# Linear attention inside a macaron block: half heads in blocks of their own, one product for sine and cosine, features moved through device memory

## The chip, the cores and the metric

The kernel runs on one core of a Trainium2 chip, as one program. Time is device microseconds (us) of the execution, the median of several runs. TensorE (PE) multiplies matrices, VectorE (DVE), ScalarE (ACT) and GpSimd (POOL) work elementwise, and SyncE (SP) issues transfers (DMAs). Each engine takes its own instructions in order; semaphores order the engines against each other.

## The reference, cut to what matters

Two layers, each a feed-forward, an attention and a feed-forward with residual connections, over 4 sequences of 512 tokens with 512 channels. The change is in the first layer's attention:

```python
q = (hidden_states @ Wq.T + bq)   # 16 heads of 32; k and v: 8 heads of 32
q = q * cos + _rotate_half(q) * sin          # rotate_half(x) = concat(-x2, x1), the two halves of a head
k = k * cos + _rotate_half(k) * sin
def _softmax_kernel(x, R):                   # R: 16 x 32
    x = x / jnp.maximum(jnp.sqrt(jnp.sum(x * x, -1, keepdims=True)), 1e-06)
    p = jnp.einsum('...d,ed->...e', x, R)
    return jnp.concatenate([jnp.sin(p), jnp.cos(p)], axis=-1) / math.sqrt(F)
kv  = jnp.einsum('bhsf,bhsd->bsfd', kp, v)   # per token: a sum over heads
out = jnp.einsum('bhsf,bsfd->bhsd', qp, kv)
return out.reshape(b, s, HID) @ Wo.T + bo
```

For every token, the features of the 16 query heads meet those of the 8 key heads (each used twice) of the same token. The feed-forward of this layer routes each token to one of 64 tiles and adds a spline value; that of the second layer multiplies by large matrices.

## The kernel before

**Order.** A set-up turns and splits the weights into f16 high and low parts. Then come the four sequences ("groups") of the first layer's attention, and then the second layer, two feed-forwards around an attention. The order on each engine is written out by hand. Every engine has one function for a pass of the attention: `b_tensor` (PE), `b_scalar` (ACT), `b_vector` (DVE), `b_pool` (POOL), `b_sync` (SP). `b_tensor`, `b_scalar`, `b_vector` and `b_pool` are called for i = -1, 0, 1, 2, 3. In pass i, `now` = i is the group whose scores and sums are made, `new` = i + 1 the one whose queries and keys are made, `look` = i + 2 the one whose spline step is prepared, and `back` = i - 1 the one that is already routed for the next feed-forward. So pass -1 has no `now`, pass 2 has no `look`, pass 3 no `new`.

**The sweep.** In a loop over y = 0 to 16, PE does for `now` `score(y)` (two f16 products into `SCORE_BANK`) and `weighted(y - 1)` (16 small f32 products into `SUM_BANK`), with DVE's `mask` between them. After each four of them ACT (`sums`, line 1455) and DVE (line 1631) evict the sum bank as f16 high and low parts. Woven in at fixed y are the steps of `new`: `project` (12 f16 products per block of 128 channels, at `QK_AT`), ACT's `projected` (bias and scale, line 1461), `rotate` (an f32 product with the matrix `rot`, line 1330, at `ROT_AT`), POOL's product with the cosine (line 1549), DVE's `rope` (lines 1638 and 1639: the rotated block times sine, then the sum), POOL's square (line 1552), and `length` (line 1336: an f32 product that sums the squares of each head). There are six blocks: two of keys, then four of queries; a block has four heads of 32 channels. At y = 12 to 14 `lengths`, `inverse` and `refine` make the inverse lengths.

**The tail.** After the loop, for each block z, PE's `turns(z)` spreads the inverse lengths over the channels (line 1345) and multiplies by the random matrix (line 1348), which stands twice in `k.rt`, for the sine and the cosine feature. ACT copies the spread lengths (line 1475). DVE's `angle(z)` multiplies (line 1659), adds the phase and a rounding constant (line 1663) and subtracts the whole turns (line 1664). ACT takes the sine (line 1477) and writes `f_hi` (line 1480), DVE writes `f_lo` (line 1671, `low(z)`). In between stand the values (`value(u)`), the output product (`output(u)`, `residual(u)`), the spline and norm work of `look` (DVE only, between the angles) and the routing of `back`. At the end of the tail come ACT's norm for `look` and the turning of its rows (line 1851), on which the next sweep's `project` depends.

**The features.** `score` needs them with the 32 features of a head on 32 partitions, heads behind each other, in three bands of 32 partitions (`k.ks` for keys: high, high, low; `k.qs` for queries: high, low, high). `b_spread` (line 1570) moves them there straight from `f_hi` and `f_lo`, 12 DMAs for the keys and 24 for the queries of each group, half of them on SP and half on POOL. ACT's `keys(g)` (line 1488) then regroups the keys into `k.ksg`. SP also stores the values to the DRAM tensor `values` (line 1605) and loads them back as `k.vr` in eight DMAs (line 1609), between the first and the second query spread. `score(0)` waits for all query DMAs, `weighted(0)` for `k.vr`.

Of the kernel before, what the change touches and what calls it, by code (L numbers as in the profile page):

```python
# [40 lines left out]
BIG = 1.0e30  # L41


def host_constants():
# [17 lines left out]
    headpad = (r[:, None] // 32 + 20 == np.arange(44)[None, :]).astype(np.float32)  # L62
    same = (r[:, None] % GROUP == np.arange(GROUP)[None, :]).astype(np.float32)
    phase = np.where(r % 32 < 16, np.float32(0.0), np.float32(0.25)).astype(np.float32)[:, None]
    mean64 = (r[:, None] // 64 == r[None, :] // 64).astype(np.float32) / np.float32(64)
    phase2pi = (phase * np.float32(2 * np.pi)).astype(np.float32)
# [3 lines left out]
    parts = [("ident", ident), ("had", had), ("rot", rot), ("cos", np.cos(ang)),  # L70
             ("sin", np.sin(ang)), ("key", key), ("iota", iota), ("causal", causal),
             ("pick", pick), ("headpad", headpad), ("same", same), ("phase", phase),
             ("phase2pi", phase2pi), ("mean64", mean64), ("pattern", pattern)]
# [19 lines left out]
b_v_done b_v_in b_v_out b_vr b_qk_done b_qf b_cos b_rot b_rope b_sq b_nsum b_n2 b_ln b_n b_r b_proj b_p b_spread b_y  # L93
b_reduced b_feat b_f_hi b_f_lo b_ks b_ks2 b_ksg b_qs b_qs2 b_s b_mask b_pv b_ot_hi b_ot_lo b_out b_res b_bo
# [51 lines left out]
def phase_buffers(k, v):  # L146
# [16 lines left out]
    k.spread, a = v.at(a, [24, 6 * P], F32)  # L163
# [116 lines left out]
def place(k, nc, ctx):  # L280
# [19 lines left out]
    k.rt, at = v.at(at, [P, P], F32)  # L300
# [313 lines left out]

def setup_sync(k, sp):
    s, d = k.s, k.d

    def rows_of(w):
        return w.rearrange("(r p) n -> p r n", p=P)

    def load_nat(group, pieces):

        if group >= 2:
            sp.wait_ge(s["nat_turned"], tiles_turned(group - 2))
        at = 4 * (group % 2)
        for src, n in pieces:
            sp.dma_start(k.nat[:, at:at + n, :], src).then_inc(s[f"nat_in{group % 2}"], 32 // len(pieces))
            at += n
# [8 lines left out]
    for name, n in (("L1_ffn_Wscale_ug", 32), ("L1_ffn_SU_ug", 4), ("L1_ffn_SU_dp", 16), ("L1_ffn_Wscale_dp", 4),  # L637
                    ("L0_ffn_ln_gamma", 4), ("L0_ffn_ln_beta", 4), ("L0_attn_bq", 4), ("L0_attn_bk", 2)):
        sp.dma_start(k.rt[at:at + n, :], d[name].rearrange("(b p) -> b p", p=P)).then_inc(s["param_in"], 16)
# [26 lines left out]
    for j in range(8):  # L666
        sp.dma_start(k.rt[32 * (j // 2):32 * (j // 2) + 32, 16 * j:16 * j + 16],
                     d["L0_attn_rand_matrix"].rearrange("e d -> d e")).then_inc(s["b_in"], 16)
# [56 lines left out]
def setup_tensor(k, pe):  # L725
# [11 lines left out]
    pe.wait_ge(s["param_in"], 208)  # L737
    pe.transpose(k.ps[:, 5, 0:VECTORS], k.rt[0:VECTORS, :], k.c["ident"][0:VECTORS, 0:VECTORS]).then_inc(s["vec_turned"], 1)
# [4 lines left out]
    for g in range(W0_GROUPS):  # L743
        pe.wait_ge(s[f"nat_in{g % 2}"], 32 * (g // 2 + 1))
# [5 lines left out]
    def turned(n, r):  # L750
        i, g = n // 3, n % 3
        if r == 0:
            if g < 2:
                group = W0_GROUPS + 2 * i + g
                pe.wait_ge(s[f"nat_in{group % 2}"], 32 * (group // 2 + 1))
# [168 lines left out]
def setup_vector(k, V):  # L924
# [8 lines left out]
    e.wait_ge(s["param_in"], 208)  # L933
# [8 lines left out]
    e.tensor_tensor(k.wscale[:, 0:FB], k.wscale[:, 0:FB], k.wscale[:, FB:2 * FB], ALU.mult).then_inc(s["up_scale"], 1)  # L942
    e.tensor_scalar(k.su_ug, k.su_ug, float(HID) ** -0.5, None, ALU.mult).then_inc(s["up_scale"], 1)
# [258 lines left out]
SUM_BANK = 5  # L1202
PROJ_BANK = (2, 3)
ROT_BANK = 4
# [6 lines left out]
LAST_BANK, LAST_KEY = (2, 3), 4  # L1211
QK_AT = (0, 1, 3, 4, 6, 7)
ROT_AT = (2, 3, 5, 6, 8, 9)
# [65 lines left out]
def b_tensor(k, pe, i):  # L1279
# [38 lines left out]
    def project(t):  # L1318
        if t == 0:
            pe.wait_ge(s["n_lo"], 2 + KC * (new + 1))  # L1320
        if t >= 2:
            pe.wait_ge(s["b_qf"], 6 * new + t - 1)
# [1609 lines left out]
```

## Time and profile before

| | |
|---|---|
| median of 3 runs | 2294.91 us (2294.13 to 2296.39) |
| the profiled execution, its own time | 2296.02 us |
| its span, first to last instruction | 2294.2 us |
| mean granted PE clock (share of full) | 0.923 |
| PE, DVE, ACT, POOL busy | 2006.6, 1268.6, 726.7, 258.7 us |
| linear attention (passes i = -1 to 3) | 229.7 to 675.7 us |
| one issue of `b_spread` on POOL / on SP | 0.533 / 0.597 us |
| one issue of the `vr` loads, on SP | 0.486 us |

The profile is of one execution. Busy time doesn't say what an engine waits for; the rows below therefore include timelines. A row of a timeline has the start, the length, the engine, the line of the kernel, the operation, what it writes and reads, how many were merged (x), and in brackets the idle time before it with the one who ended it. PE's f32 products appear as two records each.

### The profile page before, as it was taken

To read this page: it belongs to the slowest core of one execution; us is meant where nothing else is said; L and a number is where in the kernel's file an instruction comes from. 1 tells how busy PE (TensorE), PEld (TensorE's weight loads), DVE (VectorE), ACT (ScalarE), POOL (GpSimd) and SP (SyncE) were. 2 spreads that over 40 slices of the span, in tenths; PEclk is the share of its full clock that TensorE was granted. 3 is DMA by queue.
4 is the path that set the end of the run, shared out by engine and by line. 5 is a ranking of instruction groups with operands and counts; after the bars stand their busy time and mean duration, and the time that the engine had idled before them with its cause. 6 is when DMAs were issued, how large, how long until landed. Compare 5 with 4: busy or idle time off the path is not lost. (4 is left out here: it accounts for less than half of the span.)

```text
span 2294.2 us, 29080 instructions
## 1 busy us (share of the span) xinstructions
PE 2006.6 (87%) x11854; PEld 944.4 (41%) x11854; DVE 1268.6 (55%) x2323; ACT 726.7 (32%) x1131; POOL 258.7 (11%) x236
## 2 busy tenths in 40 slices
PE   4784868887862999999999999989998999999998
PEld 3442333333332444444444444444444444444443
DVE  5777457576566554545574356626574456533322
ACT  4562132332412222232253223522343234412211
POOL 3630222312200000001000100001000100000000
PEclk7986778988865999999999999999999999999999
DMA  7224030211322222221111111111111111122321
GB/s 259 92 74 172 0 60 17 44 43 18 58 77 75 83 92 92 100 75 38 47 65 37 57 45 56 56 55 37 38 65 37 65 53 50 56 101 101 116 102 58
DMA packets 87680, 158.71 MB, mean 69 GB/s; under 512 B 44342, under 2 KB 51324, under 8 KB 82812
## 3 DMA queue, kind: packets, MB, share of 16 engines
q1 hardware_dynamic: 85244, 152.14, 20.3%
q0 software_dynamic: 2304, 4.72, 0.9%
q8 instruction: 94, 1.54, 0.3%
q14 instruction: 38, 0.31, 0.0%
HBM read 128.52 MB, written 18.87 MB: 64 GB/s over the span
## 5 line engine op out<-in xcount | busy, mean ns | idle before, releaser
L1184 PE MATMUL ps<-arena 128*128 128x512 f16 (+1 forms) x4512 | 1015.5, 380 | 22.6 <-DVE arena L1989 12.9
L1184 PEld LDWEIGHTS ps<-arena 128*128 128x128 f16 x4512 | 435.3, 99 | 543.2 <-issue 48.3
L1934 PE MATMUL ps<-arena 128*128 128x512 f16 x1536 | 349.0, 383 | 29.5 <-DVE arena L1980 16.3
L1934 PEld LDWEIGHTS ps<-arena 128*128 128x128 f16 x1536 | 147.4, 98 | 207.4 <-issue 29.4
L1989 DVE SCALAR_TENSOR_TENSOR arena<-arena,ps 128x512 f32<-128x512 f32 x128 | 87.9, 686 | 210.0 <-ACT arena L1956 209.3
L1956 ACT ACTIVATE arena<-ps,arena 128x512 f32<-128x512 f32 x128 | 87.6, 684 | 362.1 <-PE ps L1184 362.0
L2541 ACT ACTIVATE arena<-ps 128x1024 f32<-128x1024 f32 (+3 forms) x128 | 90.1, 704 | 254.5 <-PE ps L2450 254.5
L2646 DVE CAST arena<-arena 128x1024 f16<-128x1024 f32 (+3 forms) x128 | 66.2, 517 | 150.5 <-ACT arena L2541 148.5
L2612 DVE TENSOR_REDUCE arena<-ps 128x2 f32<-128x256 f32 (+3 forms) x128 | 99.6, 819 | 65.1 <-PE ps L2394 65.1
L2017 DVE SCALAR_TENSOR_TENSOR arena<-ps,arena 128x512 f32<-128x512 f32 x64 | 44.0, 687 | 139.6 <-PE ps L1934 139.4
L1998 DVE SCALAR_TENSOR_TENSOR arena<-ps,arena 128x512 f32<-128x512 f32 x128 | 95.7, 748 | 39.2 <-PE ps L1184 39.1
L2648 DVE TENSOR_TENSOR arena<-arena 128x1024 f16<-128x1024 f32 (+3 forms) x128 | 111.4, 870 | 4.4
L2592 POOL TENSOR_TENSOR arena<-arena 128x512 f16<-128x512 f32 x32 | 37.1, 1159 | 643.6 <-ACT arena L2519 643.6
L1980 DVE TENSOR_TENSOR arena<-arena 128x512 f16<-128x512 f32 x128 | 90.8, 710 | 4.0 <-ACT arena L1948 4.0
L1948 ACT ACTIVATE arena<-arena 128x512 f16<-128x512 f32 x128 | 79.7, 623 | 17.5 <-DVE arena L1998 17.5
L2596 POOL TENSOR_TENSOR arena<-arena 128x512 f32<-128x512 f32 x16 | 19.0, 1186 | 581.5 <-DVE arena L2659 581.5
L1851 PE MATMUL ps<-arena 128*128 128x128 f32 x192 | 33.5, 334 | 55.1 <-ACT arena L2066 55.1
L1623 DVE TENSOR_TENSOR arena<-ps,arena 128x256 f32<-128x256 f32 x128 | 47.9, 418 | 58.7 <-PE ps L1299 58.2
L2448 PE MATMUL ps<-arena 32*128 32x512 f16 (+3 forms) x768 | 72.9, 293 | 0.0
L731 PE MATMUL ps<-arena 128*128 128x128 f32 x240 | 45.9, 337 | 30.3 <-DVE arena L968 17.5
L2516 ACT ACTIVATE arena<-ps 128x512 f32<-128x512 f32 x32 | 19.1, 597 | 166.7 <-PE ps L1184 166.7
L1312 PE MATMUL ps<-arena 128*32 128x64 f32 x1024 | 42.1, 294 | 28.5 <-DVE arena L1623 14.5
(268 smaller groups left out, 2436.2 us busy)
## 6 DMA issues: line engine op xcount, KB each, us to landing
arena<-wug_dram SPq DMA_DIRECT2D x128, 512.0 KB, 3.3
arena<-wd_hi_dram SPq DMA_DIRECT2D x16, 1024.0 KB, 5.0
arena<-wd_lo_dram SPq DMA_DIRECT2D x16, 1024.0 KB, 7.2
wug_dram<-arena SPq DMA_DIRECT2D x4, 2048.0 KB, 15.1
arena<-arena SPq DMA_DIRECT2D x72, 64.0 KB, 2.9
arena<-arena POOLq DMA_DIRECT2D x72, 64.0 KB, 2.7
arena<-_attn_hidden_states_dram SPq DMA_DIRECT2D x4, 1024.0 KB, 11.8
arena<-in_L_ffn_W_up_dram SPq DMA_DIRECT2D x8, 512.0 KB, 4.8
```

Source lines behind the costliest of these rows:

```text
L1184: ins = pe.matmul(out, left[a](c), right[b](c), start=(at == 0), stop=(at == 3 * n - 1))
L1934: ins = pe.matmul(k.ps[:, bank, :], act[x][:, slot, cols], wd[y][:, f, :], start=(f == 0 and m == 0), stop=(f == 7 and m == 2))
L1948: e.activation(k.act_hi[:, g % ACT_SLOTS, :], k.prod[:, g % 2, :], ACT.Copy).then_inc(s["f_hi"], 1)
L1956: e.activation(k.th[:, g % 2, :], k.ps[:, GATE_BANK, :], ACT.Tanh, scale=k.wscale[:, FB + a:FB + a + 1])\
L1980: e.tensor_tensor(k.act_lo[:, g % ACT_SLOTS, :], k.prod[:, g % 2, :], k.act_hi[:, g % ACT_SLOTS, :], ALU.subtract)\
L1989: e.scalar_tensor_tensor(out=th, in0=th, scalar=1.0, in1=k.ps[:, GATE_BANK, :], op0=ALU.add, op1=ALU.mult)\
L1998: e.scalar_tensor_tensor(out=k.prod[:, g % 2, :], in0=k.ps[:, UP_HALF_BANK, :], scalar=k.wscale[:, a:a + 1], in1=th, op0=ALU.mult, op1=ALU ...
L2448: pe.matmul(k.ps[:, bank, queries], x[rows, 4 + b, keys], y[rows, b, queries], start=False, stop=False)
L2541: e.activation(k.p32[:, t % 2, :, queries], k.ps[:, 0:2, queries], ACT.Exp, scale=SCORE).then_inc(s["c_exp"], 1)
L2612: e.tensor_reduce(k.mx[:, u, 4 * b + 2 * j:4 * b + 2 * j + 2], k.ps[:, bank:bank + 2, 0:(u + 1) * P], AXX, ALU.max).then_inc(s["c_max"], 1)
L2646: e.tensor_copy(k.p_hi[:, t % 2, :, queries], k.p32[:, t % 2, :, queries]).then_inc(s["c_p_hi"], 1)
L2648: e.tensor_tensor(k.p_lo[:, t % 2, :, queries], k.p32[:, t % 2, :, queries], k.p_hi[:, t % 2, :, queries], ALU.subtract).then_inc(s["c_p_l ...
```

## The change

Every head is cut into its two halves of 16 channels, and a block now holds one half of eight heads: the blocks come in pairs (first halves, second halves). Rotating is then a matter of adding or subtracting the partner block. The product with `rot` goes, and so does ACT's `projected`: DVE's `rope` takes the block from PSUM, adds the bias and multiplies by cosine and by sine (with the scale folded into the tables), and POOL subtracts or adds the partner. The random matrix gives the 16 angles of a head once, as a sum over the two half blocks; sine and cosine are then two blocks made from the same angles, with the phase a constant. `turned(0)` and `turned(1)` stand in the sweep at `TURN_AT`, `turned(2)` in the tail; three spreads in place of six. The sum bank is doubled (4 and 5). The features are stored to a DRAM tensor `feat` and loaded back into their bands, high parts by SP, low parts by POOL; POOL takes the eight `vr` loads. ACT makes the features 3 and 4 before `keys(0)`. Weights and biases are loaded in the new order of channels, by more and smaller DMAs.

```diff
-SUM_BANK = 5
+SUM_BANK = (4, 5)
 PROJ_BANK = (2, 3)
-ROT_BANK = 4
-ROT_AT = (2, 3, 5, 6, 8, 9)
+TURN_AT = (14, 15)
...
 def load_nat(group, pieces):
-    load_nat(0, [(rows_of(d["L0_attn_Wq"])[:, 0:2], 2), (rows_of(d["L0_attn_Wq"])[:, 2:4], 2)])
-    load_nat(1, [(rows_of(d["L0_attn_Wk"]), 2), (rows_of(d["L0_attn_Wv"]), 2)])
+    load_nat(0, [(halves_of(d["L0_attn_Wq"], z), 1) for z in range(4)])
+    load_nat(1, [(halves_of(d["L0_attn_Wk"], z), 1) for z in range(2)] + [(rows_of(d["L0_attn_Wv"]), 2)])
...
     def weighted(y):
-        if y % 4 == 0 and y:
-            pe.wait_ge(s["b_ot_lo"], TPC * now + y // 4)
+        if y % 4 == 0 and y >= 8:
+            pe.wait_ge(s["b_ot_lo"], TPC * now + y // 4 - 1)
...
-    def rotate(z):
-        pe.wait_ge(s["b_qf"], 6 * new + z + 1)
-        need(pe, s["b_rope"], 6 * new + z)
-        pe.matmul(k.ps[:, ROT_BANK, :], k.c["rot"], k.qf[:, z, :], start=True, stop=True).then_inc(s["b_rot"], 1)
...
+    def turned(a):
+        pe.wait_ge(s["b_rot"], 6 * new + 2 * a + 2)
+        if a == 0:
+            pe.wait_ge(s["b_rope"], 6 * (new + 1))
+        else:
+            need(pe, s["b_y"], 3 * new + a - 1)
+        for half in range(2):
+            ins = pe.matmul(k.ps[:, PROJ_BANK[a % 2], :], k.rt[:, half, :], k.qr[:, 2 * a + half, :], start=(half == 0),
+                            stop=(half == 1))
+        ins.then_inc(s["b_proj"], 1)
+    def spread(a):
+        if a == 0:
+            pe.wait_ge(s["b_r"], new + 1)
+            if now is not None:
+                pe.wait_ge(s["b_ot_lo"], TPC * now + 3)
+        need(pe, s["b_spread"], 3 * new + a)
+        pe.matmul(k.ps[:, WIDE_BANK, :], k.spread[:, a * P:(a + 1) * P], k.r2, start=True, stop=True).then_inc(s["b_p"], 1)
...
 (ACT, the tail)
-    for z in range(4):
-        turns(z)
+    spread(0)
+    feature(0)
+    spread(1)
+    feature(1)
+    feature(2)
+    spread(2)
+    feature(3)
+    feature(4)
     keys(0)
     keys(1)
-    turns(4)
+    feature(5)
     keys(2)
     keys(3)
-    turns(5)
...
 (POOL)
+        for a in range(3):
+            e.wait_ge(s["b_rope"], 6 * new + 2 * a + 2)
+            for half, op in enumerate((ALU.subtract, ALU.add)):
+                z = 2 * a + half
+                e.tensor_tensor(k.qr[:, z, :], k.qr[:, z, :], k.qf[:, 2 * a + 1 - half, :], op).then_inc(s["b_rot"], 1)
+            for z in (2 * a, 2 * a + 1):
+                e.wait_ge(s["b_rot"], 6 * new + z + 1)
+                need(e, s["b_nsum"], 6 * new + z - 1)
+                e.tensor_tensor(k.q2[:, z % 2, :], k.qr[:, z, :], k.qr[:, z, :], ALU.mult).then_inc(s["b_sq"], 1)
+        b_low_spread(k, e, new)
...
+def b_store(k, eng, part, z, sem):
+    f = (k.f_hi, k.f_lo)[part]
+    eng.dma_start(k.d["feat"][part, z // 2][:, z % 2], f[:, z, :]).then_inc(sem, 16)
+def b_load(k, eng, part, a, rows, sem):
+    stack, heads = (k.ks, slice(0, 8)) if a == 0 else (k.qs, slice(8 * a - 8, 8 * a))
+    eng.dma_start(stack[32 * rows:32 * rows + 32, heads, :], k.d["feat"][part, a].rearrange("h s e t -> (s e) h t"))\
+        .then_inc(sem, 16)
+def b_low_spread(k, e, i):
+    s, scratch = k.s, k.d["values"]
+    need(e, s["b_qs2"], 32 * i)
+    for a in range(3):
+        for z in (2 * a, 2 * a + 1):
+            e.wait_ge(s["b_f_lo"], 6 * i + z + 1)
+            b_store(k, e, 1, z, s["b_lo_out"])
...
+        if a == 1:
+            need(e, s["b_s"], PAIRS * i)
+            need(e, s["b_pv"], PAIRS * i)
+            e.wait_ge(s["b_v_out"], 16 * (i + 1))
+            for h in range(8):
+                e.dma_start(k.vr[GROUP * h:GROUP * h + GROUP], scratch[:, 32 * h:32 * h + 32]
+                            .rearrange("(g t) d -> t g d", t=GROUP)).then_inc(s["b_vr"], 16)
+        e.wait_ge(s["b_lo_out"], 96 * i + 32 * (a + 1))
+        b_load(k, e, 1, a, 1 if a else 2, s["b_qs2" if a else "b_ks2"])
...
 def b_sync(k, sp, i):
+    need(sp, s["b_qs"], 64 * i)
+    for a in range(3):
+        for z in (2 * a, 2 * a + 1):
+            sp.wait_ge(s["b_f_hi"], 6 * i + z + 1)
+            b_store(k, sp, 0, z, s["b_hi_out"])
...
+        sp.wait_ge(s["b_hi_out"], 96 * i + 32 * (a + 1))
+        for rows in ((0, 2) if a else (0, 1)):
+            b_load(k, sp, 0, a, rows, s["b_qs" if a else "b_ks"])
+        if a == 0:
+            sp.wait_ge(s["b_v_in"], TPC * (i + 1))
+            need(sp, s["b_vr"], 128 * i)
+            sp.dma_start(scratch.rearrange("(u p) n -> p u n", p=P), k.v0).then_inc(s["b_v_out"], 16)
...
     def rope(z):
+        e.wait_ge(s["b_qk_done"], 6 * new + z + 1)
+        bias = k.bqk[:, ORDER[z]:ORDER[z] + 1]
+        for to, table in ((k.qr, "cos"), (k.qf, "sin")):
+            ins = e.scalar_tensor_tensor(out=to[:, z, :], in0=k.ps[:, PROJ_BANK[z % 2], :], scalar=bias, in1=k.c[table],
+                                         op0=ALU.add, op1=ALU.mult)
+        ins.then_inc(s["b_rope"], 1)
...
     def angle(z):
+        a, half = z // 2, z % 2
+        ang, turns = k.ang[:, half, :], k.turns[:, a % 2, :]
+        if half == 0:
+            e.wait_ge(s["b_proj"], 3 * new + a + 1)
+            e.wait_ge(s["b_spread"], 3 * new + a + 1)
+            e.scalar_tensor_tensor(out=turns, in0=k.ps[:, PROJ_BANK[a % 2], :], scalar=float(1 / (2 * np.pi)), in1=turns,
+                                   op0=ALU.mult, op1=ALU.mult).then_inc(s["b_y"], 1)
+            e.wait_ge(s["b_y"], 3 * new + a + 1)
         need(e, s["b_f_lo"], 6 * new + z - 1)
-        V.link(e.tensor_scalar(ang, turns, k.c["phase"], ROUND, ALU.add, ALU.add))
+        V.link(e.tensor_scalar(ang, turns, PHASE[half], ROUND, ALU.add, ALU.add))
```

## Rows read from the trace of the kernel before

**Rows 1.** The page, part 1: busy us of each engine, share of the span, instructions.
```profile
PE 2006.6 (87%) x11854; PEld 944.4 (41%) x11854; DVE 1268.6 (55%) x2323; ACT 726.7 (32%) x1131; POOL 258.7 (11%) x236
```

**Rows 2.** Stretches: length, busy PE, PEld, DVE, ACT, POOL; clock, DMA share, GB/s.
```profile
319.10:374.90 55.80, 47.67 (x412) 21.54 (x412) 32.51 (x75) 7.75 (x13) 13.06 (x12) 0.91 0.01 1
374.90:418.20 43.30, 35.50 (x140) 17.02 (x137) 31.75 (x61) 23.33 (x34) 13.78 (x22) 0.87 0.43 79
...
479.40:531.90 52.50, 43.33 (x189) 23.14 (x185) 36.86 (x69) 27.40 (x40) 13.77 (x22) 0.83 0.36 66
...
591.80:633.20 41.40, 37.41 (x172) 18.91 (x168) 23.80 (x37) 21.56 (x30) 13.76 (x22) 0.87 0.49 83
633.20:675.70 42.50, 24.58 (x338) 14.84 (x337) 33.37 (x83) 9.62 (x17) 0.00 (x0) 0.62 0.02 6
675.70:2294.20 1618.50, 1511.29 (x8843) 688.65 (x8843) 824.51 (x1413) 480.40 (x748) 80.08 (x68) 0.97 0.20 68
```

**Rows 3.** Groups of instructions from 229 to 693 us, shapes apart.
```profile
L1330 PE MATMUL ps<-arena 128*128 128x512 f32 x48 | 30.7, 727 | 15.0 <-DVE arena L1639 15.0
...
L1659 DVE SCALAR_TENSOR_TENSOR arena<-ps,arena 128x512 f32<-128x512 f32 x24 | 16.5, 688 | 20.1 <-PE ps L1348 11.3 <-ACT arena L1475 8.8
...
L1663 DVE TENSOR_SCALAR arena<-arena 128x512 f32<-128x512 f32 x24 | 11.7, 488 | 0.9
```

**Rows 4.** PE in order of time, passes i = -1 and i = 0: start, length, idle before.
```profile
261.46 2.05 PE L1330 MATMUL ps<-arena 128*128 128x512 f32 x2 [3.23 <-DVE arena L1639]
...
319.12 0.38 PE L1299 MATMUL ps<-arena 96*128 96x256 f16 x2 [0.56 <-DMA arena<-arena]
...
344.74 1.02 PE L1330 MATMUL ps<-arena 128*128 128x512 f32 x2
...
356.67 0.67 PE L1312 MATMUL ps<-arena 128*32 128x64 f32 x16 [2.08 <-DVE arena L1631]
...
369.60 0.67 PE L1312 MATMUL ps<-arena 128*32 128x64 f32 x16 [2.35 <-DVE arena L1631]
```

**Rows 5.** DVE in order of time, the tails of i = -1 and i = 0.
```profile
299.92 0.69 DVE L1659 SCALAR_TENSOR_TENSOR arena<-ps,arena 128x512 f32<-128x512 f32 x1
...
377.70 0.69 DVE L1659 SCALAR_TENSOR_TENSOR arena<-ps,arena 128x512 f32<-128x512 f32 x1 [1.33 <-PE ps L1348]
...
399.69 0.69 DVE L1659 SCALAR_TENSOR_TENSOR arena<-ps,arena 128x512 f32<-128x512 f32 x1
...
405.52 0.69 DVE L1659 SCALAR_TENSOR_TENSOR arena<-ps,arena 128x512 f32<-128x512 f32 x1 [1.75 <-ACT arena L1475]
```

**Rows 6.** ACT in order of time, the tail of i = 0.
```profile
376.08 0.60 ACT L1475 ACTIVATE arena<-ps 128x512 f32<-128x512 f32 x1 [0.43 <-PE ps L1345]
...
402.95 1.99 ACT L1488 ACTIVATE arena<-arena 96x1024 f16<-96x1024 f16 x2
...
408.25 0.63 ACT L1480 ACTIVATE arena<-arena 128x512 f16<-128x512 f32 x1
```

**Rows 7.** POOL in order of time, the end of the tail of i = -1.
```profile
310.38 3.18 POOL L1570 DMA_DIRECT2D arena<-arena  x6 [6.98 <-DVE arena L1671]
```

**Rows 8.** The DMA issues of three lines, durations in ns, and time to landing.
```profile
L1570 SPq DMA_DIRECT2D arena<-arena x72: 585/597/1509, 289.2 to 627.9; - x72
L1570 POOL DMA_DIRECT2D arena<-arena x72: 533/533/702, 289.8 to 627.5; - x72
...
L1609 SPq DMA_DIRECT2D arena<-values_dram x32: 308/486/487, 307.4 to 624.2; - x32
...
DMA to landing us min/median/max: 2.7/3.9/5.2
...
DMA to landing us min/median/max: 3.1/3.1/3.2
```

**Rows 9.** The first loads on SP, and PE's first turns.
```profile
8.37 0.47 SPq L627 DMA_DIRECT2D arena<-in_L_attn_Wk_dram  x1
...
12.84 6.21 PE L731 MATMUL ps<-arena 128*128 128x128 f32 x32
```

More of the change, by code:

```diff
@@ L612, in tiles_turned, with nat_loaded @@
     return 4 * (W0_GROUPS + 3 * (g // 2) + g % 2 + 1)
+def nat_loaded(group):
+    return 32 * (group // 2 + 1) + (32, 16)[group % 2]
 def setup_sync(k, sp):
@@ L665, in setup_sync @@
     sp.wait_ge(s["rt_zeroed"], 1)
-    for j in range(8):
-        sp.dma_start(k.rt[32 * (j // 2):32 * (j // 2) + 32, 16 * j:16 * j + 16],
-                     d["L0_attn_rand_matrix"].rearrange("e d -> d e")).then_inc(s["b_in"], 16)
+    for h in range(8):
+        for half in range(2):
+            sp.dma_start(k.rt[16 * h:16 * h + 16, half, 16 * h:16 * h + 16],
+                         d["L0_attn_rand_matrix"].rearrange("e d -> d e")[16 * half:16 * half + 16])\
+                .then_inc(s["b_in"], 16)
     store_down(3)
@@ L1406, in b_tensor @@
     body = back is not None and new is not None
-    for z in range(4):
-        turns(z)
-        value(z)
-    turns(4)
+    if new is not None:
+        spread(0)
+    value(0)
+    value(1)
+    if new is not None:
+        spread(1)
+    value(2)
+    value(3)
+    if new is not None:
+        spread(2)
+        turned(2)
     output(0)
-    turns(5)
     output(1)
@@ L1468, in inverse, with spread, feature @@
         e.activation(k.nr[0:24, 1, :], k.nr[0:24, 1, :], ACT.Exp, scale=-0.5).then_inc(s["b_n"], 1)
-    def turns(z):
+    def spread(a):
         if new is None:
             return
-        e.wait_ge(s["b_p"], 6 * new + z + 1)
-        need(e, s["b_reduced"], 6 * new + z - 1)
-        e.activation(k.turns[:, z % 2, :], k.ps[:, WIDE_BANK, :], ACT.Copy).then_inc(s["b_spread"], 1)
+        e.wait_ge(s["b_p"], 3 * new + a + 1)
+        if a >= 2:
+            e.wait_ge(s["b_reduced"], 6 * new + 2 * a - 2)
+        e.activation(k.turns[:, a % 2, :], k.ps[:, WIDE_BANK, :], ACT.Copy).then_inc(s["b_spread"], 1)
+    def feature(z):
+        if new is None:
+            return
         e.wait_ge(s["b_reduced"], 6 * new + z + 1)
-        e.activation(k.ang[:, z % 2, :], k.ang[:, z % 2, :], ACT.Sin, bias=k.c["phase2pi"], scale=-float(2 * np.pi))\
-            .then_inc(s["b_feat"], 1)
+        e.activation(k.ang[:, z % 2, :], k.ang[:, z % 2, :], ACT.Sin, bias=k.c["phase"][:, z % 2:z % 2 + 1],
+                     scale=-float(2 * np.pi)).then_inc(s["b_feat"], 1)
         e.wait_ge(s["b_feat"], 6 * new + z + 1)
@@ L1496, in b_scalar @@
             sums(y // 4 - 1)
-        if new is not None:
-            if y in QK_AT:
-                projected(QK_AT.index(y))
-            if y == SPREAD_AT + 1:
-                inverse()
+        if new is not None and y == SPREAD_AT + 1:
+            inverse()
         if look is not None and y == LOOK_START + 1:
@@ L1518, in b_scalar @@
     body = back is not None and new is not None
-    for z in range(4):
-        turns(z)
+    spread(0)
+    feature(0)
+    spread(1)
+    feature(1)
+    feature(2)
+    spread(2)
+    feature(3)
+    feature(4)
     keys(0)
     keys(1)
-    turns(4)
+    feature(5)
     keys(2)
     keys(3)
-    turns(5)
     if look is not None:
@@ L1560, in b_pool @@
             e.tensor_tensor(xt, xt, k.bo, ALU.add).then_inc(s["b_bo"], 1)
-def b_spread(k, e, quarters, stack, parts, blocks, heads, sem):
-    f = (k.f_hi, k.f_lo)
-    for part in range(3):
-        for j in quarters:
-            dst = stack[32 * part:32 * part + 32].rearrange("p (b j) t -> p j b t", j=4)[:, j, heads]
-            e.dma_start(dst, f[parts[part]][32 * j:32 * j + 32, blocks, :]).then_inc(sem, 16)
-def b_keys_spread(k, e, i, quarters, ks):
-    s = k.s
-    if i == 0:
-        e.wait_ge(s["ug_out"], 16 * NCH)
-    e.wait_ge(s["b_f_lo"], 6 * i + 2)
-    need(e, s["b_ksg"], 4 * i)
-    b_spread(k, e, quarters, k.ks, (0, 0, 1), slice(0, 2), slice(0, 2), s[ks])
```

164 lines of the change are left out of this document (64 added, 100 removed).

## The prediction

> **What bounds the kernel now.** I read the page first: PE is busy for 2006.6 of 2294.2 us [rows 1]. That share says little about this change, which touches only the first attention layer and a little of the set-up. So the second view is the table of stretches [rows 2]. After 675.7 us come 1618.5 us in which PE is busy for 1511.3 at a clock of 0.97; no line of that code is touched. The linear attention lies between 229.7 and 675.7 us, 446 us, as five passes of `b_tensor`. Each pass has a sweep (the loop over y) and a tail (after the loop, when the angles are made). The sweeps of the passes i = 0, 1, 2 are PE's: 47.7 busy of 55.8 us in i = 0. In the tail of i = 0 PE is busy for 35.5 of 43.3 us, but partly at half clock, and DVE for 31.8: the tail is paced by a ring of DVE and ACT, which the timelines show.
>
> In the tail of i = 0 `angle(0)` starts on DVE at 377.70 and `angle(4)` at 399.69 [rows 5]; up to there DVE is full with the angles and the next group's scatter and norm work. `angle(5)` comes 5.83 us after `angle(4)`, after a wait for ACT, because ACT puts two `keys` copies (1.99 us) in front of the copy that it waits for [rows 5, 6]. ACT ends its last `f_hi` at 408.88 (408.25 + 0.63). From there a chain that the change doesn't touch (table load, norm, turns) leads to the next sweep: 418.2, 9.3 us later. The next sweep also waits for the features: at 319.12 PE had waited 0.56 us for a DMA [rows 4]. So compute and transfers arrive almost together today, in the tail of i = -1 at 19.2 us after `angle(4)` (299.92) [rows 2, 5]. What the change does to either path decides.
>
> **The sweep.** Every f32 product of 128x512 is two records of PE. Six rotations go in each of four passes: 48 records, 30.7 us [rows 3], 7.7 per pass. Of the six products with the random matrix (`L1348`) four move from the tail into the sweep, at y = 14 and 15. At full clock a pair of records takes 1.02 to 1.05 us [rows 4] (the ends being modelled), and these four run in a busy stretch; so 4.2 come in, and 3.5 net go out. The second sum bank ends the wait of `weighted` for the eviction of the quarter just summed: 2.08 and 2.35 us in i = 0 [rows 4]. Not all of this is gained, since in the last quarter each step still goes score, mask, sum through DVE, and POOL now makes four operations for a pair before it is done with its two `length` inputs, no fewer than before. I take 1 of the 4.4. Sum: 4.5 a sweep, 13.5 for i = 0, 1, 2. Bounds: 1 (only the net product time of a stretch that DVE mostly paces) and 8 (all of both) a sweep.
>
> In i = -1 there are no scores. The six rotations (6.2 us there, at full clock mostly) and a wait of 3.23 us for `rope` [rows 4] go; the two moved products fit in the time in which PE now waits for ACT and DVE to refine the lengths. Some of the wait comes back because lengths follow POOL: 6 us. The last sweep (i = 3) has no new group; DVE is busy for 33.4 of its 42.5 us [rows 2] and I give it 1.5.
>
> DVE's `rope` stays two operations of 0.69 us. ACT loses `projected`, which lay beside PE. These are free: DVE and ACT have 23 and 48 us idle in the sweep of i = 0 [rows 2].
>
> **The tail.** `angle(0)` no longer follows a product behind the spread: ACT's copy ended at 376.68 and DVE started at 377.70 [rows 5, 6], so 1.0 here and about 1.3 where PE is at half clock, 4.4 for four. One multiplication (0.69 us plus its gap, 0.72 [rows 3]) serves two blocks; two of the three saved lie ahead of `angle(4)`: 1.4 in the tails that DVE fills (i = -1, 0, 1) and, with the ring's wait gone, some 3.3 in i = 2, where DVE is busy for only 23.8 of 41.4 us [rows 2]. 7.5 together. From `angle(4)` to the last ACT operation it was 9.2 us (399.69 to 408.88). Now: angle 1.9 (0.69 + 0.49 + 0.69), sine and copy 1.4 (0.63 of it the copy [rows 6]), two `keys` 2.0, sine and copy 1.4, two `keys` 2.0: 8.7. 0.5 each, 2 in all. From the pass with routing (i = 1), whose chain partly follows PE and DVE, I take back 1.5.
>
> **Set-up.** Wq, Wk and the biases come in six more DMAs in front of the four loads of x, at some 0.47 us each for the large ones [rows 9]; PE starts its turns only when Wq is there (12.84). Between 0 and 2.8 us later; I take 2. The random matrix needs eight more issues much later, hidden behind a wait of SP.
>
> Sum of this, if no transfer is late: 13.5 + 6 + 1.5 + 4.4 + 7.5 + 2 - 1.5 - 2 = 31.4 us faster.
>
> **The transfers.** Now the disputed part. Before, 18 DMAs on SP and 18 on POOL per group, 64 KB each, took the features straight from buffer to buffer; the eight loads of `vr` were on SP: 0.49 us for each issue [rows 8]. Now blocks of 128 KB are stored (12) and loaded (9, at 256 KB) and the eight `vr` loads sit on POOL, ahead of the second low load, the third pair of low stores and the third low load. Each `vr` load has 512 runs of 128 bytes, a store 128 runs and a load 256 runs of 1 KB; POOL's DMAs before had 32 rows of 2 KB.
>
> Time from the start of `angle(4)`, called t: `value(3)` stands one operation of 0.69 before `angle(4)` in DVE's order, so the values can be stored at t - 0.6, and land 3.1 us later (about t + 2.7 with the hand-overs): then `vr` can begin. Then 8x, with x for one `vr` issue on POOL; then a load and a store issue, the store's landing 3.1 and the load's landing 3.9 (both from issue) [rows 8]. PE is ready for the sweep at t + 8.7 + 9.5 = t + 18.2 (9.3 after ACT's end in i = 0 and 9.5 in i = -1, its wait taken off). SP's own path is early enough: last `f_hi` at t + 6.7, store 3.1, two issues, landing 3.9: t + 14.2. `keys` are no problem: their blocks left ten microseconds earlier.
>
> POOL's path is t + 10.4 + 8.7x, if the other issues grow with x in proportion to their runs. Lower bound of x: 0.533, POOL's own row; then t + 15.0, hidden. Upper bound: cost in proportion to runs, 0.533 / 32 x 512 = 8.5 us. Between them: if POOL must wait until each has landed, 3.9 us. On SP 512 runs cost no more (0.487) than 32 rows (0.597) [rows 8], so the fixed part should prevail; but POOL isn't SP. I take x = 1.3, nearest to POOL's own row and above it. Then POOL's path ends at t + 21.7, 3.5 late, in i = -1, 0 and 2: 10.5 us. The tail of i = 1 is 52.5 us long, not 43.3 [rows 2], so it has 8 or 9 us more to hide in. The transfers are hidden up to x = 0.9 and eat the whole gain at x = 2.03 (26 us per us of x, 8.7 more above 1.85).
>
> [...] No row of this trace has a POOL DMA with many runs.
>
> DVE's `L1663`, 0.488 us where its other 128x512 f32 operations take 0.69 [rows 3], runs twice a pair beside POOL's issues. [...]
>
> **Rivals.**
> 1. x is at most 0.9: transfers hidden. -31.4 us, 2263.5. For it: SP's row. Chance 0.25.
> 2. x about 0.9 to 1.9, my forecast, 2264 to 2291. Chance 0.37.
> 3. POOL becomes the bound: x over 2.03. With x = 2.6, 26 x 1.7 + 8.7 x 0.75 - 31.4 = 19 us slower, 2314; if every `vr` load waits for the landing of the one before (3.9), 2360. For it: nothing overlaps with POOL's queue, and three later transfers stand behind the eight. Against it: POOL's last six issues of a tail took 3.18 us, 0.53 each, though the `vr` transfers kept the DMA engines busy beside them [rows 7]. Chance 0.32.
> 4. The gain in the sweeps doesn't come because DVE's masks pace them: 1 a sweep in place of 4.5, with x = 1.3: 2285. It can go with 1 or 2 and is counted in them. What is left, 0.06, is a draw, with x near the crossing.
>
> **The numbers.** The profiled execution took 2296.0 us (span 2294.2), 1.1 above the median of three runs, 2294.9. 2296.0 - 31.4 + 10.5 = 2275.1; against the median 2274. The range 2256 to 2325 reaches from hidden transfers with 2 or 3 us more from each sweep to x = 2.9. The forecast's own range is 2264 to 2291. A change of 0.2% (4.6 us) is about what the measurement can tell. Faster 0.62, within it 0.06, slower 0.32.
>
> **What would show it.** No `L1330`, 15 f32 products a pass for 24; sweeps of i = 0 and 1 near 51 and 56 us; no wait of `weighted` for the low eviction; `angle(4)` some 2.5 us nearer to the tail's start; `angle(5)` right behind `low(4)`; POOL's eight `vr` issues at about 1.3 us each; PE's first score waiting 3 to 4 us for a load of the feature tensor. If those issues are 0.5 us, there is no wait and the gain is full; if they are over 2 us, PE waits ten or more at the start of the sweeps, and at half clock afterwards. I am wrong in the sweep if DVE's idle time before the masks stays where it is while PE's doesn't shrink.

## The result, and the profile after

The change makes the kernel slower: 2338.49 us (median of four, 2331.21 to 2339.2) against 2295.52 beside it, ratio 1.0182 [1.0166, 1.0198]. Forecast were 2274 to 2275 us (the text gives both) and a range of 2256 to 2325. The profile shows rival 3: POOL's queue became the bound.

The profiled execution is the fastest of the four (2331.21, span 2329.4); the others took 2338.07 to 2339.2. From the last score product of the attention to the end it has 1614.3 us. In before and in all twelve kernels of the experiments that stretch has 1621.7 to 1623.7, so the 7 us or more that it is short here are not the change's. So stages are compared up to the last score product, which starts at 671.2 us in before and at 715.1 in after: 43.9 us later, the difference of the medians (43.0).

The page of after, part 1, against [rows 1]:

```profile
PE 1950.0 (84%) x11782; PEld 928.5 (40%) x11782; DVE 1258.2 (54%) x2312; ACT 706.0 (30%) x1095; POOL 267.1 (11%) x232
```

PE has 56.6 us less work in a span 35 us longer. The table of stretches of after, cut at the first product of each sweep and tail, with the columns of [rows 2]:

```profile
239.30:275.30 36.00, 31.91 (x120) 13.64 (x120) 19.66 (x38) 1.86 (x3) 13.85 (x12) 0.91 0.00 0
275.30:338.20 62.90, 15.74 (x74) 9.70 (x75) 27.62 (x56) 21.74 (x31) 10.91 (x17) 0.66 0.31 80
338.20:389.50 51.30, 48.40 (x408) 22.07 (x408) 32.45 (x73) 3.54 (x6) 13.90 (x12) 0.88 0.01 1
389.50:452.20 62.70, 29.83 (x126) 15.29 (x122) 30.71 (x60) 22.44 (x32) 13.92 (x21) 0.70 0.32 80
...
505.30:569.20 63.90, 34.69 (x174) 20.41 (x170) 34.98 (x66) 25.93 (x37) 13.79 (x20) 0.76 0.31 78
...
617.00:678.40 61.40, 29.83 (x175) 16.20 (x176) 21.57 (x37) 19.96 (x27) 14.29 (x21) 0.77 0.33 82
```

The sweep of i = 0 is 51.3 us for 55.8. The tails of i = 0 and 2 are 62.7 and 61.4 for 43.3 and 41.4, those of i = 1 63.9 for 52.5 [rows 2]; PE is busy for half of them. What it waits for stands in the list of PE's waits (us in total, times, longest) and, for the first tail (that of i = -1), in its timeline:

```profile
PE ps L1309 <- DMA arena<-feat_dram: 87.2, 4, 25.9
```

```profile
311.88 3.65 PE L1887 MATMUL ps<-arena 128*128 128x128 f32 x16 [20.46 <-ACT arena L2102]
...
338.20 0.58 PE L1309 MATMUL ps<-arena 96*128 96x256 f16 x2 [22.67 <-DMA arena<-feat_dram]
```

The four waits of the first score (line 1309) for a load of the feature tensor are 22.67, 22.54, 16.08 and 25.93 us; before there was one, of 0.56 [rows 4]. PE was ready at 315.5 (311.88 + 3.65). POOL's timeline says what the load was behind:

```profile
302.49 0.64 POOL L1614 DMA_DIRECT2D arena<-values_dram  x1 [3.96 <-issue]
307.24 0.65 POOL L1614 DMA_DIRECT2D arena<-values_dram  x1 [4.10 <-issue]
310.40 0.63 POOL L1614 DMA_DIRECT2D arena<-values_dram  x1 [2.51 <-issue]
...
327.20 0.64 POOL L1614 DMA_DIRECT2D arena<-values_dram  x1 [2.52 <-issue]
327.83 0.59 POOL L1593 DMA_DIRECT2D arena<-feat_dram  x1
330.54 1.22 POOL L1586 DMA_DIRECT2D feat_dram<-arena  x2 [2.13 <-issue]
334.54 0.60 POOL L1593 DMA_DIRECT2D arena<-feat_dram  x1 [2.78 <-DMA feat_dram<-arena]
```

Each `vr` issue lasts 0.64 us, but 2.5 us and more of idle time stand before it that the profile puts down to nothing ("issue"). The period is mostly 3.2 us, eight take 25.3 (302.49 to 327.83), and the next issue, a load of 256 runs, comes without any wait. The view of line 1614 has the time from issue to landing of the 32 `vr` loads:

```profile
DMA to landing us min/median/max: 2.8/3.0/4.7
```

Load by load the same view gives what POOL waits for. The first load takes 4.4 us to land (at 306.9), the second is issued at 307.24; that one lands at 310.1, the third is issued at 310.40; that lands at 314.2, the fourth is issued at 314.49. In all four tails each of the 28 issues behind a first one comes 0.30 us after the landing of the load before it. In the first tail the first load of the row seems to wait in the same way for POOL's own store before it: that lands at 302.14, the load is issued at 302.49, and the values were in memory at 300.71.

A second loss is in the set-up: the attention starts at 239.3 us and not, as in before, at 229.7.

### The profile page after: what moved, and what is told of

The parts are those of the page before. It is cut to its first block and busy times, and to the rows that moved or that the text cites. A ratio compares the mean times of both kernels' runs of the same rounds, so it can differ in the third digit from the quotient of the medians.

```text
span 2329.4 us, 28766 instructions
## 1 busy us (share of the span) xinstructions
PE 1950.0 (84%) x11782; PEld 928.5 (40%) x11782; DVE 1258.2 (54%) x2312; ACT 706.0 (30%) x1095; POOL 267.1 (11%) x232
## 2 busy tenths in 40 slices
DMA packets 76584, 164.92 MB, mean 71 GB/s; under 512 B 27750, under 2 KB 39334, under 8 KB 71846
## 3 DMA queue, kind: packets, MB, share of 16 engines
q1 hardware_dynamic: 72550, 154.69, 20.2%
q0 software_dynamic: 3904, 8.41, 1.4%
## 5 line engine op out<-in xcount | busy, mean ns | idle before, releaser
L1195 PE MATMUL ps<-arena 128*128 128x512 f16 (+1 forms) x4512 | 1005.1, 377 | 36.9 <-DVE arena L1726 15.6
L1309 PE MATMUL ps<-arena 96*128 96x256 f16 x128 | 29.0, 315 | 87.2 <-DMA arena<-feat_dram 87.2
```

Of the source, the lines that this page charges most:

```text
L1195: ins = pe.matmul(out, left[a](c), right[b](c), start=(at == 0), stop=(at == 3 * n - 1))
```

## The experiments

All were compared with runs of before on the same chip (medians 2294.3 to 2295.2). The table is worked out from the timelines of PE: start of the attention, from there to the first score product of i = 0, sum of the four sweeps and of the three tails between them (first score to last score, last score to next first), and the rest.

| kernel | us (median) | ratio to before | attention from | to first score | sweeps | tails | rest |
|---|---|---|---|---|---|---|---|
| before | 2294.91 | 1 | 229.7 | 89.4 | 204.2 | 148.0 | 1623.0 |
| after | 2338.49 | 1.0182 | 239.3 | 98.9 | 181.0 | 195.9 | 1614.3 |
| vr_on_sync | 2268.0 | 0.9878 | 237.5 | 80.2 | 184.8 | 139.9 | 1623.7 |
| setup_whole | 2334.25 | 1.0169 | 230.8 | 100.7 | 183.4 | 193.6 | 1621.7 |
| both_mended | 2260.15 | 0.985 | 230.9 | 82.1 | 183.1 | 140.1 | 1622.6 |
| one_sum_bank | 2263.69 | 0.9863 | 231.1 | 82.1 | 185.9 | 140.3 | 1623.0 |
| vr_last_on_sync | 2255.74 | 0.9829 | 232.5 | 76.6 | 189.2 | 134.2 | 1621.7 |

**1. The loads back on SP** (vr_on_sync).

```diff
 b_low_spread, a == 1:
-            for h in range(8):
-                e.dma_start(k.vr[...], ...).then_inc(s["b_vr"], 16)
 b_sync, a == 1, behind the two loads:
+            for h in range(8):
+                sp.dma_start(k.vr[...], ...).then_inc(s["b_vr"], 16)
```

> The eight vr loads go from POOL's queue to SP's, behind SP's two loads of the first query pair; all else as after. (A) POOL's queue is what is late: in the trace of after the eight loads take 25 us there in each tail and the PE then waits 20 to 22.5 us for the last feature load; with them gone the first score product should start about 4 us after the PE's last product of the tail, so 20 to 22 us a tail less, 80 to 88 us in all: 2250 to 2260, and the idle time ahead of each vr issue on SP is nil. (B) The memory or the DMA engines are what is slow (4096 runs of 128 bytes): the loads take their 25 us on SP as well, and the time stays at 2330 to 2340.

2268.0 us, ratio 0.9878 [0.9863, 0.9893]: 70.5 us less than after. The eight issues take 6.56 us on SP in the first tail, one behind the other, with the same runs and the same memory. So neither the memory nor the DMA engines set the 25 us, and (A) holds. It gives 10 to 18 us less than expected, since PE still waits 13.8 us for features, in three tails: SP's last stores now stand behind the `vr` loads, and in the first tail POOL waits 6.91 us for its last store to land.

**2. A larger `dynamic_dma_scratch_size`** (ring_twice, ring_half_more). Two numbers of the program are changed and nothing in the order of its work: this setting of the launch, and `ARENA`, the kernel's own memory, which both runs declare 1024 bytes per partition smaller.

```diff
-    nc = _bacc.Bacc("TRN2", ..., dynamic_dma_scratch_size=1024)
+    nc = _bacc.Bacc("TRN2", ..., dynamic_dma_scratch_size=2048)   # ring_half_more: 1536
```

> Nothing moved; the space that the launch sets aside for POOL's DMA descriptors is 2048 bytes per partition where it was 1024. (R) A vr load (512 runs, 32 on each of 16 DMA engines) does not fit beside the one before it, so each issue waits until the one before has landed: with twice the space three fit, eight loads take 8 to 11 us where they took 25, the wait ahead of the first score product falls by 14 to 17 us a tail, and the time by 56 to 68 us, to 2270 to 2282. (Q) POOL's own work for 512 runs takes 3.2 us whatever is under way, or (M) the memory takes it: no change, 2330 to 2340, and the period between the issues stays at 3.2 us.

> As ring_twice, with 1536 bytes per partition for POOL's descriptors, between after (1024, one vr load at a time, eight in 25.3 us, 2338.5) and ring_twice (2048, three at a time, eight from 300.48 to 312.9 us, 2280.9). [...]

ring_twice: 2280.91 us (five runs, 2268.49 to 2283.49), ratio 0.9925 [0.9901, 0.9949]. ring_half_more: 2301.12 us, 1.0032 [1.0019, 1.0044]. POOL's timeline of the first tail with 2048 bytes, and with 1536:

```profile
300.48 1.53 POOL L1614 DMA_DIRECT2D arena<-values_dram  x2 [2.15 <-DMA values_dram<-arena]
302.25 0.63 POOL L1614 DMA_DIRECT2D arena<-values_dram  x1 [0.24 <-issue]
306.23 1.88 POOL L1614 DMA_DIRECT2D arena<-values_dram  x3 [3.35 <-issue]
311.67 1.25 POOL L1614 DMA_DIRECT2D arena<-values_dram  x2 [3.57 <-issue]
312.91 0.58 POOL L1593 DMA_DIRECT2D arena<-feat_dram  x1
```

```profile
305.03 1.26 POOL L1614 DMA_DIRECT2D arena<-values_dram  x2 [4.16 <-issue]
309.33 1.25 POOL L1614 DMA_DIRECT2D arena<-values_dram  x2 [3.04 <-issue]
313.34 1.26 POOL L1614 DMA_DIRECT2D arena<-values_dram  x2 [2.76 <-issue]
314.59 0.58 POOL L1593 DMA_DIRECT2D arena<-feat_dram  x1
```

With 1024, 1536 and 2048 bytes the loads go by one, two and three, eight take 25.3, 15.9 and 12.4 us in the first tail, and PE's waits for the features are 87.2, 48.2 and 29.2 us in all. (In the last two tails of ring_twice eight take 16.7 and 16.8 us, so (R)'s 8 to 11 us were too few; its range for the whole time, 2270 to 2282, held.) So the setting bounds how many `vr` loads are under way on POOL's queue, and (Q) and (M) fall: with the same runs and the same bytes the period of 3.2 us is gone. `ARENA` can't tell 1536 from 2048, since it is the same in both. That the setting is a space for descriptors, as the expectations have it, is the author's reading; the runs show what it does to the issues. If each load takes an equal part of it, a `vr` load takes more than 512 and at most 682 bytes, an estimate from the three sizes (two don't fit in 1024, three do in 2048). (R)'s 32 runs on each of 16 engines agree with SP's queue: it has 89446 packets in vr_on_sync and 72550 in after (the page, part 3), 528 for each of the 32 loads, or 33 an engine if they are shared evenly. On POOL's queue it is 32 packets a load (3904 in after, 2880 in vr_on_sync), so there they don't count the runs. The sizes don't explain every wait. In ring_twice the third load is held for 0.24 us, and in ring_half_more the second for 0.85, until POOL's store before the row has landed (4.2 us from issue in both). With a quarter of a load's part for the store, which has 128 runs, two loads and the store would take at most 1536 bytes, so by this estimate there was room in ring_half_more.

So does another reading fall that the period of 3.2 us would allow, that DVE's operations beside the issues hold POOL up: they are the same in all three kernels, and with the larger settings up to three issues stand back to back at 0.63 us.

**3. The same bytes in more loads** (vr_in_halves), 16 loads of 256 runs on POOL, with 1024 bytes.

```diff
-                e.dma_start(k.vr[GROUP * h:GROUP * h + GROUP], ...)
+                for g in (0, 16):
+                    e.dma_start(k.vr[GROUP * h:GROUP * h + GROUP, g:g + 16], ...)
```

> After with each vr load on POOL's queue cut in two (16 loads of 256 runs, 16 descriptors on each engine, where there were 8 of 512); the same bytes, order and descriptor space. (R) Three such loads fit in the space in which one of the whole ones did, so the queue waits for the oldest of three and not for the only one: 16 loads in 14 to 18 us in place of 25, 7 to 11 us less a tail, 2295 to 2310. (Q) If POOL's work per run sets the pace, or (M) the memory does, 25 us as in after and 2330 to 2340.

2324.28 us, ratio 1.0129 [1.0113, 1.0146]: 14.2 us less than after, half of the least that (R) expected (28). From POOL's timeline:

```profile
313.26 1.68 POOL L1615 DMA_DIRECT2D arena<-values_dram  x3 [3.87 <-issue]
316.98 1.68 POOL L1615 DMA_DIRECT2D arena<-values_dram  x3 [2.03 <-issue]
320.67 1.68 POOL L1615 DMA_DIRECT2D arena<-values_dram  x3 [2.01 <-issue]
324.37 0.56 POOL L1615 DMA_DIRECT2D arena<-values_dram  x1 [2.01 <-issue]
```

Three go together, as (R) says, but POOL doesn't put in a fourth when the oldest is done. The three that are issued from 316.98 on land at 319.3, 319.9 and 320.3, and the next three start at 320.67, 0.35 us after the last landing. So here the next three wait for the whole group, and 16 loads take 24.3 us (300.63 to 324.92), one less than eight of the whole ones (3.1 less in the last tail). The last load of the tail is issued 4.4 us sooner than in after (330.11 for 334.54): the row began 1.9 us sooner, took 1.0 less, and what follows it 1.5 less.

**4. The loads last on POOL** (vr_last).

```diff
         b_load(k, e, 1, a, 1 if a else 2, s["b_qs2" if a else "b_ks2"])
+    need(e, s["b_pv"], PAIRS * i)          # the eight loads, out of the loop over a
+    e.wait_ge(s["b_v_out"], 16 * (i + 1))
+    for h in range(8): ...
```

> The eight vr loads stay on POOL but are issued last, behind the third feature store and load. If it is their order ahead of the features that costs, the score products start 20 us sooner in each tail and the time falls to 2255 to 2265. If it is their length (25 us for eight), the first weighted product, which needs them and comes one step after the first scores, waits in place of the first score product: 0 to 5 us less a tail, 2318 to 2338, and the wait shows at the weighted product for b_vr.

2328.23 us, ratio 1.0143 [1.0128, 1.0158]. The first score starts early; PE's timeline:

```profile
316.93 0.43 PE L1309 MATMUL ps<-arena 96*128 96x256 f16 x2 [0.42 <-DMA arena<-feat_dram]
...
339.34 0.68 PE L1322 MATMUL ps<-arena 128*32 128x64 f32 x16 [18.44 <-DMA arena<-values_dram]
```

The wait has moved to the first weighted product, 68.4 us in four. The loads' length costs, not their place.

**5. This part of the change alone** (before_vr_pool), on the kernel before.

```diff
 b_sync:  -    for h in range(8): sp.dma_start(k.vr[...], ...)
 b_pool:      b_first_spread(k, e, new, (2, 3), "b_qs2")
          +    for h in range(8): e.dma_start(k.vr[...], ...)
              b_second_spread(k, e, new, (2, 3), "b_qs2")
```

> The kernel before with one thing changed: the eight vr loads go to POOL's queue, ahead of its last six spreading loads; everything else of the change is left out. (R) They take 25 us there as in after, from about 307.4 us (when the values are in memory) to 333 us in the first tail, the last six spreads land near 340 us where the first scores began at 319.1: 20 us a tail, 2360 to 2380. If the 25 us came only with the features' way through memory, the loads take 5 to 6 us on POOL and the time stays within 5 us of 2295.

2355.06 us, ratio 1.0264 [1.0248, 1.0279]: 59.8 us slower, 5 short of the range. The eight issues start at 308.74 to 331.43 with the period of 3.2 us, each again behind the landing of the one before, and the first score waits in each tail, 62.4 us in all, 15.6 a tail for the 20 expected. The feature tensor has no part in it.

**6. The set-up** (setup_whole, before_half_loads, before_tile_loads). After loads Wq and Wk in six DMAs of 8 heads x 16 rows. setup_whole takes whole rows again and makes the order in PSUM:

```diff
-    load_nat(0, [(halves_of(d["L0_attn_Wq"], z), 1) for z in range(4)])
+    load_nat(0, [(rows_of(d["L0_attn_Wq"])[:, 0:2], 2), (rows_of(d["L0_attn_Wq"])[:, 2:4], 2)])
...
+                out = out.rearrange("p (s h e) -> p h s e", s=2, e=16)   # the transposes' output; two evictions a tile
```

> The query and key weights are loaded in their natural row order again, four loads of whole rows; the order of the half heads is made in the PE's transposes (their output's columns) and in two evictions a tile in place of one. If the loads whose slowest dimension is 8 run at half rate and make the set-up late (157 to 220 GB/s where before had 340 to 400), the attention starts at 229.7 to 232.5 us in place of 239.3, and the time is 7 to 9.6 us less: 2329 to 2331. If the late start has another cause (sixteen small loads of the random matrix in place of eight, two more of the biases), it stays at 2336 to 2340.

> The kernel before with the query and key weights loaded as in after: six loads of 128 rows, each of 8 heads by 16 rows with a stride of 32 rows between the heads (the queries and keys are then of channels in another order than the rotation takes, so attention weighs other products; every instruction stays). If the shape of these loads is what makes the set-up of after late, the attention starts 7 to 9.6 us later than in before and the time is 2301 to 2305. If it is the biases' loads or the random matrix's, 2295 +- 2.

> As before_half_loads in number, size and order of the loads (six of 128 rows, 256 KB each), but each takes 128 rows that follow one another, which is one dimension of 128 in place of 8 by 16 (again queries and keys take other channels, here the same as in before, only the loads are cut smaller). If the outermost dimension of 8 is what halves the rate, this runs at 340 to 400 GB/s and the time is 2295 +- 2; if six smaller loads are the cause, it is as late as before_half_loads, 2301 to 2305.

setup_whole: 2334.25 us, ratio 1.0169 [1.0154, 1.0185]; the attention starts at 230.8 us, 8.5 sooner, and the last score 6.5 us sooner than in after. By the medians it is 4.2 us, below the 7 to 9.6 expected, but the same edit takes 7.9 us off vr_on_sync (7, below). before_half_loads: 2302.33, ratio 1.0031 [1.0018, 1.0044]. before_tile_loads: 2295.81, ratio 1.0002 [0.9992, 1.0011]. Stretches of the first microseconds (the last two columns are DMA share and GB/s), of before, after, before_half_loads and before_tile_loads in turn, one block each:

```profile
9.00:13.00 4.00, 2.03 (x9) 1.95 (x10) 1.70 (x9) 0.00 (x0) 0.00 (x0) 1.00 0.97 329
...
16.00:20.00 4.00, 3.04 (x19) 2.81 (x17) 3.40 (x6) 3.26 (x7) 0.00 (x0) 1.00 1.05 390
```

```profile
9.00:13.00 4.00, 1.72 (x9) 1.55 (x8) 1.82 (x8) 0.21 (x1) 0.00 (x0) 1.00 0.49 137
...
16.00:20.00 4.00, 1.26 (x6) 1.26 (x7) 0.00 (x0) 0.11 (x1) 0.00 (x0) 1.00 1.07 197
```

```profile
9.00:13.00 4.00, 1.86 (x8) 1.78 (x8) 1.70 (x9) 0.00 (x0) 0.00 (x0) 1.00 0.47 159
```

```profile
9.00:13.00 4.00, 1.86 (x8) 1.78 (x8) 1.70 (x9) 0.00 (x0) 0.00 (x0) 1.00 1.00 314
```

before_half_loads takes over `halves_of` and its six loads and nothing else; the matching order in the rotation is left out, so it makes other products with the same instructions. before_tile_loads replaces `halves_of` once more:

```diff
-        return w.rearrange("(a h s e) n -> a s h e n", h=8, s=2, e=16)[z // 2, z % 2]
+        return w[z * P:(z + 1) * P, :]
```

Six loads of 256 KB with 128 rows in one dimension are as fast as before; the same number with 8 x 16 rows keep the DMA engines busy for half of the time at 137 to 159 GB/s. The attention starts at 236.6 us in before_half_loads and at 230.8 in before_tile_loads. So it is the shape, not the number. The packets under 512 B (the page) point the same way: before_half_loads has 44342 and before_tile_loads 44390, eight fewer for each of six loads, where 32 loads more bring 16 each in vr_in_halves (28262 for 27750 in after). If there is one on every DMA engine that works for a load, 8 of the 16 work for a load of 8 x 16 rows, and the share of 0.47 to 0.49 agrees. That is the author's estimate; no view shows which engines carry a load. Why the share is 1.07 at 197 GB/s a little later, with the loads of x in the queue, no run here explains.

**7. Both mended, and what is left** (both_mended, vr_last_on_sync, one_sum_bank). The edits are those of 1 and 6; then the loads of 1 put behind SP's last feature loads; then, on both_mended, one sum bank for two:

```diff
-SUM_BANK = (4, 5)
+SUM_BANK = (5, 5)
...
-        if y % 4 == 0 and y >= 8:
-            pe.wait_ge(s["b_ot_lo"], TPC * now + y // 4 - 1)
+        if y % 4 == 0 and y:
+            pe.wait_ge(s["b_ot_lo"], TPC * now + y // 4)
```

> After with the vr loads on SP's queue (as vr_on_sync, 2268.0) and the whole-row loads in the set-up (as setup_whole, where the attention began 6.7 to 8.5 us sooner than in the four runs with the other loads). If the two add, 2268 less 4 to 7: 2260 to 2264. If the sooner start is given back, because the PE's clock is the lower for it, 2265 to 2268.

> As both_mended, but the vr loads stand last in SP's queue, behind the third pair of feature loads. In vr_on_sync the loads' 6.6 us on SP made the last hi stores late, and POOL's last store took 6.9 us to land beside them where it takes 4; the first score product waited 4.0 to 5.1 us in three of four tails. If these waits go and vr still lands before the first weighted product, 4 to 5 us less in three tails than both_mended, 2245 to 2252. If the weighted product, one step behind the scores, then waits for vr instead (the loads start at about 306 us and need 8 to 10 us), nothing to 2 us a tail is won, 2255 to 2264.

> As both_mended, but the weighted sums of a sweep all go to one bank of PSUM and the PE waits for each group's lo part before the next group, as in before. The sweeps 0 to 2 of after were 4.5, 8.1 and 12.1 us shorter than in before. If the second bank is the larger part of it (the waits of the weighted product for the group's evictions were 2.1 us each, three a sweep, in before), this is 12 to 20 us slower than both_mended; if the removed rotation products are, 0 to 5 us slower.

both_mended: 2260.15 us, 0.985 [0.9837, 0.9863]; the two repairs add. vr_last_on_sync: 2255.74, 0.9829 [0.9815, 0.9842], the fastest, in the second of the two ranges expected. Its first score waits at most 2.3 us, but the weighted product now waits for the values (its PE timeline):

```profile
309.06 0.39 PE L1322 MATMUL ps<-arena 96*128 96x256 f16 x2 [0.38 <-DMA arena<-feat_dram]
314.55 0.65 PE L1335 MATMUL ps<-arena 128*32 128x64 f32 x16 [1.46 <-DMA arena<-values_dram]
```

8.5 us in three sweeps, which is why "to first score" and the tails fall by 11.4 us against both_mended and the sweeps grow by 6.1. one_sum_bank: 2263.69, 3.5 us slower than both_mended, as the second reading expects (0 to 5) and far from the 12 to 20 of the first.

## Why the prediction was wrong, point by point

**The step that failed** is "I take x = 1.3, nearest to POOL's own row and above it". The `vr` load on POOL costs 3.2 us each (25.3 for eight), near the case that the text names in rival 3 but doesn't take, waiting for the landing of the one before (3.9 there; the median landing here is 3.0). By the text's own formula x = 3.2 gives 26 x 2.3 + 8.7 x 1.35 - 31.4 = 40 us slower than before, 2335; measured 43 slower, 2338.5. That it comes so near is partly luck. The waits of that formula are 71.5 us (20 a tail, less for i = 1), and PE waited 87.2, in part because POOL's row began late (in the first tail at t + 4.95, 302.49, and not at t + 2.7); the set-up lost 7.6 us more; against that the sweeps gave 8.2 more than forecast, and the tails more too (below). The path itself doesn't add up either: the terms listed for it (2.7, 8x, 0.75x, 3.1 and 3.9) make t + 9.7 + 8.75x, and the text has 10.4 + 8.7x, 0.7 us more a tail for which it names no source. The row that misled was [rows 7]: six POOL issues in 3.18 us, each of 32 rows of 2 KB. It shows the price of issues that wait for nothing, and no row of before has a POOL DMA of 512 runs. The issue itself grew only from 0.53 to 0.64 us: the term is a wait, not work, and taking it between two prices of work was the wrong kind of estimate. For the same reason "the other issues grow with x in proportion to their runs" was wrong: the load of 256 runs behind the eighth went out at once, at 0.59 us, and the two stores behind it, shorter still, were held for 2.13 us until the eighth load had landed.

**What stood behind it** was right in its order: the load and the pair of stores in the queue, the order of the waits, PE ready at t + 18.2 (297.54 + 18.2 = 315.7, seen 315.5), and SP's path in time (in vr_last, where POOL's features are early too, the first score waits 0.42 us). The first score waited for a load of the feature tensor, as "What would show it" says, and for over ten us, as it says for issues over 2 us. This is rival 3, given a chance of 0.32.

**The set-up** was the second mis-sized term: 2 us taken, bound 2.8, measured 9.6. The step counted issues ("six more DMAs ... at some 0.47 us each") and took each transfer to run as fast as before; it is the shape that halves the rate (159 GB/s where 128 rows in one dimension have 314, experiment 6). With whole rows the attention starts 1.1 us later than before, within the bound.

**The gain in the sweeps** came. From first to last score product they are 4.3, 7.9, 9.7 and 1.3 us shorter in after (23.2; forecast 13.5 + 1.5), 4.3 in i = 0 for the 4.5 forecast. The size of i = 1 and 2 was missed, because the waits for `rope` were costed only in i = -1. PE's waits in before and in both_mended:

```profile
PE ps L1330 <- DVE arena L1639: 15.0, 7, 6.0
PE ps L1312 <- DVE arena L1623: 14.5, 9, 4.2
PE ps L1312 <- DVE arena L1631: 14.0, 7, 3.5
```

```profile
PE ps L1335 <- DVE arena L1667: 25.5, 17, 4.2
```

The rotation's 15.0 us of waits are gone. Those for the low eviction (14.0) are gone too, but 11 us of them come back as waits for the mask: in one_sum_bank the sum of both kinds is 28.4 (12.5 + 15.9), 2.9 more than with two banks. So the text's "1 of the 4.4" a sweep was about right for the bank. Rival 4 did not happen.

**The tails without the transfers.** In both_mended the three tails between the sweeps are 7.9 us shorter, though 8.8 us of waits for features (4.21 and 4.58) lie in two of them; in vr_last_on_sync 13.8, for the 9.4 that the terms give for them (3.3 + 6.1 + 1.5 - 1.5). Set-up to first score: 12.8 less there, for 9.0. In the whole, the sum "if no transfer is late" was 31.4 us; both_mended gains 34.8 and vr_last_on_sync 39. The forecast for hidden transfers, 2263.5, lies 3.4 us above both_mended.

## What to carry to other kernels

Before a DMA goes to POOL's queue, try how many of its kind are under way at once with the launch's `dynamic_dma_scratch_size`. Here it was one load of 512 runs with 1024 bytes, two with 1536 and three with 2048, and three of 256 runs with 1024. With one, each was issued 0.30 us behind the landing of the one before, and what stood behind the row came later by it; the durations of the issues (0.64 us) didn't show that, the idle time before them (2.5 us and more) did, together with the time to landing (3.0). Look at the slowest dimension of every large load too: from 9 to 13 us the loads of 256 KB with 8 x 16 rows moved 159 GB/s (before_half_loads), those with 128 rows in one dimension 314 (before_tile_loads). The reordering could be made where the data pass through PSUM, and the attention then started 1.1 us later than in before instead of 9.6 (setup_whole 230.8, after 239.3, before 229.7). The price for POOL's queue that was taken from transfers of 32 rows (0.533 us) was a lower bound here: a `vr` load cost 3.2.

## What was not expected of the hardware

With three loads of 256 runs in flight on POOL's queue, the next three came together, 2.0 us behind the last issue (3.7 us a group), so cutting a load in two won 1 us of 25. In the first tail pairs came every 4.0 to 4.3 us with 1536 bytes and a triple took 5.4 with 2048, each group 0.33 to 0.35 us behind the last landing of the group before. Why no load starts when only the first of a group has landed stays open; the stores behind the eighth load in after did not wait for everything, for the feature load between them was still under way. On SP the eight loads were issued in 6.56 us where before they took 4.03: seven of them some 0.5 us each, as before, and one 2.8. Their landing rose from 3.9 to 6.3 us (medians). What that one issue waits for, and whether the memory, the engines or the feature transfers beside them make the landing later, no run here tells apart.
